# Third layer's first loop: two chunks of attributes in one product, and five picked chunks in eight groups instead of four

**Profile.** One profiled execution on the slowest core, in us unless ns is written; L12 is line 12 of the kernel. 1 busy time (PEld: TensorE's weight loads), 2 busy tenths in 40 slices (PEclk: granted clock), 3 DMA queues, 4 the chain that ended last, 5 costly groups with the idle time before them and its releaser, 6 DMA issues. The chain is left out here.

```text
span 5266.7 us, 125737 instructions
## 1 busy us (share of the span) xinstructions
PE 4398.5 (84%) x32160; PEld 3122.8 (59%) x32361; DVE 3243.2 (62%) x11287; ACT 2055.4 (39%) x4557; POOL 2938.6 (56%) x3036
## 2 busy tenths in 40 slices
PE   4888887888878888698988888888888888699878
PEld 2555555555555555398975555555555555499778
DVE  6766666676666676433445565555565565588833
ACT  3666666666666666311331111111111111133411
POOL 5777777777777777000007777777777777400000
PEclk9999999999999998599998999999999999755589
DMA  3333333333333333287967666666666666577387
GB/s 84 101 101 101 101 101 101 101 101 101 101 100 100 101 103 94 79 325 272 329 230 194 188 187 196 187 187 195 190 190 187 193 189 187 156 196 200 99 317 293
DMA packets 752793, 863.42 MB, mean 164 GB/s; under 512 B 482236, under 2 KB 587411, under 8 KB 727331
## 3 DMA queue, kind: packets, MB, share of 16 engines
q1 hardware_dynamic: 641670, 758.17, 44.4%
q0 software_dynamic: 96736, 99.25, 9.8%
q10 hardware_dynamic: 14078, 3.21, 0.3%
HBM read 583.78 MB, written 276.48 MB: 163 GB/s over the span
## 5 line engine op out<-in xcount | busy, mean ns | idle before, releaser
L188 POOL DMA_INDIRECT e_rows<-tab_t,e_idx x1411 | 1367.6, 969 | 1041.8 <-DMA e_idx<-in_src_l 612.0
L188 POOL DMA_INDIRECT l_comb<-in_x_rows,l_idx x1612 | 1565.4, 971 | 516.2 <-issue 487.7
L1629 PE MATMUL e_g<-y,e_hot_rows 128*128 128x448 bf16 x4221 | 967.1, 382 | 200.7 <-DVE e_hot_rows L1687 200.1
L1629 PEld LDWEIGHTS e_g<-y,e_hot_rows 128*128 128x128 bf16 x4221 | 414.0, 104 | 600.5 <-issue 322.2
L1654 ACT ACTIVATE e_sq<-e_h 128x256 f32<-128x256 f32 x403 | 168.0, 417 | 1474.9 <-DVE e_h L1717 1474.9
L1717 DVE TENSOR_TENSOR e_h<-e_p,e_rows 128x256 f32<-128x256 f32 x403 | 171.0, 424 | 700.9 <-DMA e_rows<-tab_t,e_idx 634.2
L593 DVE TENSOR_SCALAR l_hot_key<-l_iota_k,keys 128x392 bf16<-128x392 f16 x1612 | 542.3, 336 | 0.0
L1606 PEld LDWEIGHTS e_p<-w_e1e,e_att 64*128 64x128 f32 x3224 | 398.3, 191 | 211.6 <-issue 211.6
L708 PE MATMUL l_ps_c<-l_hot_key,l_hot_lane 128*128 128x512 bf16 x1411 | 454.7, 393 | 78.2 <-DVE l_hot_key L593 63.7
L723 PE MATMUL l_ps_t<-ident,l_comb 128*88 128x128 f32 x1612 | 264.0, 288 | 288.6 <-DMA l_comb<-in_x_rows,l_idx 287.1
L1606 PE MATMUL e_p<-w_e1e,e_att 64*128 64x64 f32 x3224 | 452.1, 282 | 49.3 <-DVE e_h L1717 26.2
(11 more groups left out here) (276 smaller groups left out, 6094.2 us busy)
## 6 DMA issues: line engine op xcount, KB each, us to landing
gs_blocks<-counts SPq DMA_DIRECT2D x98, 1568.0 KB, 8.3
counts<-l_win_counts SPq DMA_DIRECT2D x403, 294.0 KB
e_blk<-counts SPq DMA_DIRECT2D x49, 1568.0 KB
turned_counts<-e_turned_b SPq DMA_DIRECT2D x49, 1568.0 KB
r_blocks<-turned_counts SPq DMA_DIRECT2D x49, 1568.0 KB, 8.4
h_edges<-e_h SPq DMA_DIRECT2D x403, 176.0 KB
e_h<-h_edges SPq DMA_DIRECT2D x201, 352.0 KB, 3.5
e_att<-in_att_t SPq DMA_DIRECT2D x403, 128.0 KB
```

Source lines behind the costliest of these rows:

```text
L188: nc.gpsimd.indirect_dma_start(out=to[:, k, s, 0:D], out_offset=None, in_=tab, in_offset=bass.IndirectOffsetOnAxis(ap=idx[:, at:at + 1], a ...
L1629: last = nc.tensor.matmul(ps_g[m % 2][:, 0:STEP * D].rearrange("p (b f) -> p b f", f=D), hot_rows[:, m % 2, a, :], y3[0][:, a * STEP:(a + ...
```

**Old kernel.**

| what | value |
|---|---|
| time, median of 3 runs | 5278.55 us (5276.81 to 5285.96) |
| the profiled execution: its own time, its span | 5268.51 us, 5266.7 us |
| TensorE matmul, busy in the span | 4398.5 us (84%) |
| VectorE, busy | 3243.2 us (62%) |
| ScalarE, busy | 2055.4 us (39%) |
| GpSimd, busy | 2938.6 us (56%) |
| granted TensorE clock, mean, as a share of full speed | 0.897 |

**Computes.**

```python
def _mlp(h, W, b, gamma, beta):
    h = h @ W + b
    mu = jnp.mean(h, axis=0)
    var = jnp.var(h, axis=0)
    h = (h - mu) * jax.lax.rsqrt(var + EPS) * gamma + beta
    return h * jax.nn.sigmoid(h)
row, col = (edge_index[0], edge_index[1])
msg = _mlp(jnp.concatenate([x[row], edge_attr], axis=1), W1, b1, g1, be1)
sums = jax.ops.segment_sum(msg, col, num_segments=N)
```

**Patch.** The attributes lie in DRAM two chunks above one another (128 partitions), so that one product with a block-diagonal weight of 128 x 128 makes two chunks. In eight groups five are now picked (2, 4, 5, 7 and 8, the last being group 0 of the next eight) instead of four (1, 3, 5, 7). The 105 matmuls of the five picks are spread over the eight steps of TensorE, with three PSUM banks and five slots of `hot_rows` instead of two and two, and the keys and one-hot tiles are made at other steps. 250 chunks are picked instead of 201.

```diff
+    PICKED = (2, 4, 5, 7, 8)
+    NHY = len(PICKED) * (NG // RING)
...
-        w_e1e = sb("w_e1e", [D, D])
+        w_e1e = sb("w_e1e", [2 * D, 2 * D])
...
-                (w_e1x[:, :], P["L2_gnn_W1"][0:D, :]), (w_e1e[:, :], P["L2_gnn_W1"][D:2 * D, :]),
+                (w_e1x[:, :], P["L2_gnn_W1"][0:D, :]), (w_e1e[0:D, 0:D], P["L2_gnn_W1"][D:2 * D, :]), (w_e1e[D:2 * D, D:2 * D], P["L2_gnn_W1"][D:2 * D, :]),
...
+                nc.vector.memset(w_e1e[:, :], 0.0)
...
-            hot_rows = sb("e1_hot_rows", [128, 2, STEP, LANES], bf16, c)
+            hot_rows = sb("e1_hot_rows", [128, len(PICKED), STEP, LANES], bf16, c)
...
-            ps_g = [c.enter_context(nc.psum_tensor(f"e1_g{k}", [128, 512], fp32)) for k in range(2)]
+            ps_g = [c.enter_context(nc.psum_tensor(f"e1_g{k}", [128, 512], fp32)) for k in range(3)]
+            PER = len(PICKED)
+            BANK, BANK_BACK = (0, 1, 2, 0, 1), (2, 2, 5, 3, 3)
+            SPREAD = (0, 13, 26, 39, 52, 66, 79, 92, 105)
...
-            att = sb("e1_att", [D, RING, GE], ctx=c)
+            att = sb("e1_att", [2 * D, RING, GE // 2], ctx=c)
...
+            def rows_landed(i, k):
+
+                if k + RING in PICKED:
+                    return i * 48 + 64
+                if k in PICKED:
+                    return (i + 1) * 48 + (16 if isinstance(i, int) and picked_here(i, k) is None else 0)
+                return (i + 1) * 64
...
-                    gather_group(idx, k, rows, tab_t2, s_rows[k], SUB - k % 2)
+                    gather_group(idx, k, rows, tab_t2, s_rows[k], SUB - 1 if picked_here(i, k) else SUB)
...
-                    for s in range(SUB):
-                        last = nc.tensor.matmul(ps_p[k % 2][:, s * D:(s + 1) * D], att[:, k, s * LANES:(s + 1) * LANES], w_e1e[:, :], start=True, stop=True)
+                    for s in range(SUB // 2):
+                        last = nc.tensor.matmul(ps_p[k % 2][:, s * 2 * D:(s + 1) * 2 * D], att[:, k, s * LANES:(s + 1) * LANES], w_e1e[:, :], start=True, stop=True)
...
+                def pick(i, k):
+
+                    for t in range(SPREAD[k], SPREAD[k + 1]):
+                        r, (a, q) = t // (STEP * 3), divmod(t % (STEP * 3), 3)
+                        p = pick_at(i, r)
+                        if p is None:
+                            return
+                        if a == 0 and q == 0:
+                            pe.wait_ge(built, done(p))
+                            pe.wait_ge(chosen, done(p - BANK_BACK[r]))
+                            pe.sem_inc(pe_turn, 1)
...
-                    if k % 2:
+                    if picked_here(i, k):
                         choose(i, k)
...
-                    dve.wait_ge(s_rows[k], (i + 1) * (SUB - k % 2) * 16)
+                    dve.wait_ge(s_rows[k], rows_landed(i, k))
...
-                    if k % 2:
-                        heat(i, (k + 3) // 2)
+                    if k in (1, 2, 4):
+                        heat(i, (None, 2, 3, None, 4)[k])
+                    if k in (6, 7):
+                        heat(i + 1, k - 6)
```

More of the change, by code:

```diff
@@ L29, in build @@
     ATT = 96
-    NHY = NG // 2
     STEP = 7
@@ L1471, in build @@
             chain, moments, root_in, root_out = sem("chain"), sem("moments"), sem("root_in"), sem("root_out")
-            s_key = [sem(f"key{k}") for k in range(4)]
+            s_key = [sem(f"key{k}") for k in range(len(PICKED))]
             built, picked, chosen, placed = (sem(n) for n in ("built", "picked", "chosen", "placed"))
-            key_rows = sb("e1_key_rows", [128, 4, LANES], fp16, c)
-            hot_rows = sb("e1_hot_rows", [128, 2, STEP, LANES], bf16, c)
+            key_rows = sb("e1_key_rows", [128, len(PICKED), LANES], fp16, c)
+            hot_rows = sb("e1_hot_rows", [128, len(PICKED), STEP, LANES], bf16, c)
             masked = sb("e1_masked", [128, STEP, D], ctx=c)
-            ps_g = [c.enter_context(nc.psum_tensor(f"e1_g{k}", [128, 512], fp32)) for k in range(2)]
+            ps_g = [c.enter_context(nc.psum_tensor(f"e1_g{k}", [128, 512], fp32)) for k in range(3)]
+            PER = len(PICKED)
+            BANK, BANK_BACK = (0, 1, 2, 0, 1), (2, 2, 5, 3, 3)
+            SPREAD = (0, 13, 26, 39, 52, 66, 79, 92, 105)
+            assert SPREAD[-1] == PER * STEP * 3
             BATCH = 7
@@ L1516, in each_group, with pick_at, picked_here @@
                     step(turns + k // RING, k % RING, False)
-            def pick_at(i, m):
-                i, m = i + m // 4, m % 4
-                return i, m, i * 4 + m
+            def pick_at(i, r):
+                p = i * PER + r
+                return None if isinstance(p, int) and not 0 <= p < NHY else p
+            def picked_here(i, k):
+                at = (i, PICKED.index(k)) if k in PICKED else (i - 1, PER - 1) if k + RING in PICKED else None
+                return at if at and pick_at(*at) is not None else None
+            def rows_landed(i, k):
[4 more added lines that the diff above has]
+                return (i + 1) * 64
             def batches(k):
@@ L1531, in _, with keys_of @@
                     sp.dma_start(idx[:, k * SUB:(k + 4) * SUB], group_cols(P["src_l"], k, 4)).then_inc(s_idx[k // 4], 16)
-                def keys_of(i, m):
-                    _, m, j = pick_at(i, m)
-                    if isinstance(j, int) and j >= NHY:
+                def keys_of(i, r):
+                    p = pick_at(i, r)
+                    if p is None:
                         return
[L1537 to L1540, removed]
+                    if not isinstance(p, int) or p >= PER:
+                        sp.wait_ge(built, done(p - PER))
+                    p = sp.snap(p) if not isinstance(p, int) else p
+                    sp.dma_start(key_rows[:, r, :], hot_keys[bass.ds(p, 1), :].to_broadcast([128, LANES])).then_inc(s_key[r], 16)
                 def step(i, k, turning):
@@ L1547, in step @@
                         keys_of(0, 1)
-                    if k % 2:
-                        keys_of(i, (k + 3) // 2)
+                    if k in (0, 1, 3):
+                        keys_of(i, (2, 3, None, 4)[k])
+                    if k in (5, 6):
+                        keys_of(i + 1, k - 5)
                     if not isinstance(g, int) or g >= RING:
                         sp.wait_ge(product, done(g - RING))
-                    sp.dma_start(att[:, k, :], P["att64_t"][:, bass.ds(g * GE, GE)]).then_inc(s_att[k], 16)
+                    sp.dma_start(att[:, k, :], P["att64_t"][:, bass.ds(g * (GE // 2), GE // 2)]).then_inc(s_att[k], 16)
                     if k == 1 and isinstance(i, int) and i == 0:
@@ L1587, in step @@
                         pool.sem_inc(pool_turn, 1)
-                    gather_group(idx, k, rows, tab_t2, s_rows[k], SUB - k % 2)
-                with pool.Fori(0, NG // RING) as i:
+                    gather_group(idx, k, rows, tab_t2, s_rows[k], SUB - 1 if picked_here(i, k) else SUB)
+                for k in range(RING):
+                    step(0, k)
+                with pool.Fori(1, NG // RING) as i:
                     for k in range(RING):
@@ L1615, in step @@
                         last.then_inc(block_turned, 1)
[L1616 to L1634, removed]
+                    pick(i, k)
+                def pick(i, k):
+                    for t in range(SPREAD[k], SPREAD[k + 1]):
+                        r, (a, q) = t // (STEP * 3), divmod(t % (STEP * 3), 3)
+                        p = pick_at(i, r)
+                        if p is None:
+                            return
[3 more added lines that the diff above has]
+                            pe.sem_inc(pe_turn, 1)
+                        last = nc.tensor.matmul(ps_g[BANK[r]][:, 0:STEP * D].rearrange("p (b f) -> p b f", f=D), hot_rows[:, r, a, :],
+                                                y3[0][:, a * STEP:(a + 1) * STEP, q * D:(q + 1) * D], start=a == 0 and q == 0, stop=a == STEP - 1 and q == 2)
+                        if a == STEP - 1 and q == 2:
+                            last.then_inc(picked, 1)
                 each_group(step, pe, 1)
@@ L1678, in _, with heat @@
                     dve.sem_inc(s_, CR)
-                def heat(i, m):
-                    i, m, j = pick_at(i, m)
-                    if isinstance(j, int) and j >= NHY:
+                def heat(i, r):
+                    p = pick_at(i, r)
+                    if p is None:
                         return
-                    dve.wait_ge(s_key[m], (i + 1) * 16)
-                    dve.wait_ge(picked, done(j - 2))
+                    dve.wait_ge(s_key[r], (i + 1) * 16)
+                    dve.wait_ge(picked, done(p - PER))
@@ L1686, in heat @@
                     dve.sem_inc(dve_turn, 1)
-                    nc.vector.tensor_tensor(hot_rows[:, m % 2], key_rows[:, m:m + 1, :].to_broadcast([128, STEP, LANES]),
+                    nc.vector.tensor_tensor(hot_rows[:, r], key_rows[:, r:r + 1, :].to_broadcast([128, STEP, LANES]),
```

(25 more changed lines are left out.)

**Outcome.** New time over old: 0.9900, so faster.

| kernel | median | executions | ratio to before, 95% interval |
|---|---|---|---|
| before | 5277.68 us (5274.26 to 5285.96) | 4 | |
| changed | 5230.74 us (5209.24 to 5233.71) | 4 | 0.9900 [0.9871, 0.9929] |

The change takes 46.9 us off the median. The profiled execution was the fastest of the four, 5209.24 us with a span of 5207.3 us, so the two traces lie 59.4 us apart. Measured again in a later set of runs, the same kernel took 5216.41 us against 5270.06 us, 53.7 us less.

A forecast was written before the change was run, and what follows sets the result against it. GpSimd's issue of gathers was taken to bound the loop: 49 fewer at 1.266 us are 62 us less, nothing else moves, so 5278.55 less 62 is 5217 us, range 5207 to 5243 us.

The forecast's parts named there:

- The bound: In the loop, GpSimd starts one indirect DMA every 1.266 us, idle nearly all for issue; the gather count sets the pace.
- The size: In the loop, gathers fall from 1411 to 1362; 49 fewer at 1.266 us are 62 us less.
- Room on TensorE: Eight groups: 21 more pick matmuls cost 4.25 us, the wider product gives back 4.4 us; fits 34.2 us, 10% to spare.
- TensorE's busy time stay where it was: In the loop, TensorE's busy time stays at 257.6 of 300 us, or 30.4 us in eight groups.
- the strongest way to the other side: Wider product saves nothing; TensorE needs some 36 us in eight groups, kernel near 5310 us; chance of slower 0.04.
- The uneven load: Groups 4 and 5, 7 and 8 in a row have three gathers; early picks and TensorE two groups ahead should absorb this.

**Why the prediction was right.**

The forecast was 5217 us; 5230.74 us and, in a later set of runs, 5216.41 us were measured, with gains of 46.9 and 53.7 us where 62 us were forecast.

The main cause is the number of gathers that GpSimd issues: 1362 instead of 1411. With the fifth chunk gathered after all, and every other part of the change kept, the kernel took 5286.98 us, 70.6 us more than the changed kernel beside it (5216.41 us) and 16.9 us more than before. The other way round, 50 gathers dropped from the kernel before, with nothing else changed, gave 54.5 us.

**The bound.** That GpSimd sets the loop's pace, one gather every 1.27 us with only issue between them, was right, and it still does after the change: VectorE's wait ahead of the add ends with landed rows for 88.1 of 92.3 us.

**The size.** The term that was mis-sized is 49 gathers at 1.266 us, 62 us. The count was right, but the price of a gather was taken to stay, and the others grew in the mean: over the loop the spacing went from 1.274 to 1.281 us, which gave back 9.4 of 62.4 us in the trace. The work of VectorE was counted only as time on VectorE (20.9 to some 23 us in eight groups; 23.1 us was measured), not as something that slows GpSimd. In the traces a gather takes 0.944 us in the median, and over 0.962 us only if a VectorE instruction with two SBUF inputs runs in its first 0.15 us: of the 136 that started during the build of a one-hot tile, 62% took over 1.0 us, with a median of 1.20 us. Gathers that started 0.15 to 0.45 us into a build all ended 0.81 to 0.83 us after its end: they stood still until it was over. With nearly all builds left out the mean gather fell from 976 to 962 ns, the loop became 18.9 us shorter, and the kernel took 5189.25 us, 81.5 us less than before. That shows the cost of the builds as a whole. The share of the fifth one was not measured by itself, and the number of builds isn't the whole reason: with 50 gathers dropped from the kernel before and its 201 builds kept, the gathers grew to a mean of 980 ns as well, and the 136 that had a build in their first 0.15 us, as many as before, lost 21.1 us instead of 12.1 us, as 54 of them instead of 33 started 0.15 to 0.45 us into it. What sets the moment at which the two meet stays open. So does the rest of the 15 us by which the first median fell short: single executions of the kernel before lie between 5254.81 and 5287.18 us over three sets of runs.

**Room on TensorE.** The forecast let the wider product give back 4.4 us in eight groups and so pay for 21 more pick matmuls. The product did fall, from 1.10 to 0.61 us a group. But the balance was not needed: with five picks and the narrow product the kernel took 5211.16 us against 5270.78 us, 59.6 us less, so no gain was lost. The step was right as arithmetic and wrong in its weight. It also had TensorE's busy time stay where it was, and that fell from 1543 to 1440 us over the loop. TensorE had waited 200 us for one-hot tiles in the loop, and 233 us of its busy time had run at half clock (1.2 instead of 2.4 GHz). With the picks spread over all eight steps, with more slots and banks for them, those waits vanish; with the narrow product kept, the granted clock over the loop goes from 0.92 to 0.97, and 1029 more pick matmuls, 207 us of work at 0.202 us each, raise the busy time only from 1543 to 1560 us. The clock is about a third of that: 132 us less of busy time at half clock saves 66 us. Most of the rest is shorter product passes (0.126 us instead of 0.137 us each at full clock, some 36 us) and busy times of different steps that lie over one another, 72 us more than before.

The same run answers the strongest way to the other side that was named, a product that saves nothing and a loop of 36 us in eight groups, near 5310 us: with eight passes and 1.00 us a group, near the old 1.10 us, the loop did not get slower. The wider product alone left the loop of its trace as it was (1798 us) and gave a ratio of 0.9986 [0.9972, 0.9999], so it brings 15 us at most. What it does bring here is space: the attribute tile falls from 16 to 8 KB for each partition it uses, while the one-hot tiles grow from 3.5 to 8.75 KB.

**The uneven load.** Groups with three gathers follow each other twice in eight. This was absorbed, as forecast: GpSimd's waits for indices were 3.4 us in a stretch of 300 us, against 0.3 us before, and VectorE still waited for landed rows above all.

**What to carry to other kernels.**

Where an engine issues without a pause and the others wait for what it brings, count its issues: the gain is their number times their spacing, and cuts on other engines count only as room. Then look at what the replacement work does to the price of the issues that stay: work moved from GpSimd to VectorE can slow GpSimd, and instructions of VectorE with two SBUF inputs are the ones to suspect. And TensorE's busy share at a reduced clock overstates how full it is: look at how much of the busy time lies at half clock, and where the waits ahead of it are. Work that fills those waits can pay for a part of itself by the clock, here for about a third.

**What the runs showed of the hardware.**

- An indirect DMA of 128 rows takes 0.944 us on GpSimd (median) with 0.305 us between two. In the changed kernel 181 of 1354 were lengthened, to 1.0 to 1.4 us. Over eight traces, every lengthened one had a VectorE instruction with two SBUF inputs (`tensor_tensor` builds, sums and compares) running in its first 0.15 us, and none of 7467 without one there took over 0.962 us; a `tensor_reduce`, a copy from PSUM or an add with an input in PSUM left it alone. All 359 gathers that started 0.15 to 0.45 us into a build of 0.62 us ended 0.81 to 0.83 us after the build's end, so the build stopped them and did not only slow them.
- Two fp32 chunks of 64 rows and 64 columns put into one block-diagonal product of 128 by 128 took 0.61 us a group in four passes instead of 1.10 us in eight; eight passes of 128 rows and 64 columns took 1.00 us. The number of passes weighed most, their rows and columns little.
- A wait of 3.44 us of TensorE was followed by twelve pick matmuls at half clock, 4.64 us instead of 2.43 us. With such waits gone and 1029 more matmuls, the loop ran at a granted 0.97 instead of 0.92 of the clock, and 101 us instead of 233 us of the busy time lay at half clock.
